# A fused two-layer transformer with routed experts: another order of calls in the front of the program

**Trace summary.** The page is one execution under the profiler, slowest core; times in us unless marked ns, Lnnn a source line. Parts: engine busy times, 40 slices in busy tenths (PEclk is TensorE's granted clock), DMA queues, the critical chain, the costliest instruction groups (busy, mean ns, idle before and its releaser), DMA issues. The chain is left out here.

```text
span 869.1 us, 18264 instructions
## 1 busy us (share of the span) xinstructions
PE 767.5 (88%) x5453; PEld 609.0 (70%) x5453; DVE 714.4 (82%) x2164; ACT 674.7 (78%) x1451; POOL 366.3 (42%) x384
## 2 busy tenths in 40 slices
PE   3789999999999999999999999998567888888883
PEld 1468778777777787877778777876435677777772
DVE  4867787888889888988888888886654899999996
ACT  2457678878887986987887798785555899999994
POOL 2000010142433523324243352355353578888888
PEclk9969999999999999999999999998678999999998
DMA  7031210221302222132130220201017964555441
GB/s 256 18 93 54 73 50 26 80 68 49 129 25 74 74 80 92 51 97 74 52 120 26 74 98 7 68 32 67 26 67 207 243 189 156 177 160 172 136 130 47
DMA packets 50976, 80.77 MB, mean 93 GB/s; under 512 B 8954, under 2 KB 27838, under 8 KB 50880
## 3 DMA queue, kind: packets, MB, share of 16 engines
q1 hardware_dynamic: 39392, 52.69, 20.6%
q0 software_dynamic: 9984, 25.29, 8.2%
q10 hardware_dynamic: 1504, 1.64, 0.6%
HBM read 49.57 MB, written 32.11 MB: 94 GB/s over the span
## 5 line engine op out<-in xcount | busy, mean ns | idle before, releaser
L3388 POOL TENSOR_TENSOR R<-rstd,mhalf 128x4 f32<-128x4 f32 x16 | 20.0, 1249 | 288.3 <-DVE rstd L1921 288.3
L3556 POOL DMA_INDIRECT out<-G_y,Gid x80 | 88.4, 1105 | 19.8 <-issue 13.7
L1261 PE MATMUL bank<-E2T,G_Sh 128*128 (+1 forms) x320 | 72.0, 272 | 22.3 <-DVE G_Sl L3364 22.2
L561 PE MATMUL bank<-X,PT 128*128 128x257 f32 x320 | 83.3, 398 | 1.7 <-DVE X L1965 1.5
L3431 POOL DMA_INDIRECT rrec<-R,pos x64 | 68.0, 1062 | 33.2 <-issue 23.2
L1863 ACT ACTIVATE G_S<-bank,e1b,e1s 128x256 f32<-128x256 f32 x160 | 81.2, 563 | 0.6 <-PE bank L1249 0.6
L1249 PE MATMUL bank<-G_T,E1T 128*128 128x256 f16 x640 | 77.7, 273 | 0.7 <-issue 0.6
L3422 POOL DMA_INDIRECT hrec<-HN,pos x64 | 65.9, 1030 | 29.3 <-issue 16.3
L3549 POOL TENSOR_TENSOR rstd<-rstd,mhalf 128x2 f32<-128x2 f32 x40 | 63.9, 1597 | 22.0 <-DVE rstd L3343 14.5
L1261 PE MATMUL bank<-E2T,G_Sl 128*128 (+1 forms) x320 | 72.0, 272 | 0.0
L781 PE MATMUL bank<-E2T,Sh 128*128 128x256 f16 x256 | 62.8, 288 | 6.6 <-DVE Sl L2105 3.6
(11 more groups left out here) (370 smaller groups left out, 2512.1 us busy)
## 6 DMA issues: line engine op xcount, KB each, us to landing
G_r<-rrec SPq DMA_DIRECT2D x40, 258.0 KB
G_h<-hrec SPq DMA_DIRECT2D x40, 257.0 KB
XT<-in_xT SPq DMA_DIRECT2D x16, 512.0 KB
X<-in_x SPq DMA_DIRECT2D x16, 512.0 KB, 5.8
e1n<-in_ew SPq DMA_DIRECT2D x8, 512.0 KB
e2n<-in_ew SPq DMA_DIRECT2D x8, 512.0 KB, 3.7
rrec<-rpad SPq DMA_DIRECT2D x18, 129.0 KB, 7.6
hrec<-hpad SPq DMA_DIRECT2D x18, 128.5 KB, 7.3
```

The lines of the kernel that those rows point to most:

```text
L561: last = pe.matmul(bk[:, 0:D + 1], PT[b % 2][:, o:o + P], X[b % 2][:, k, :], start=k == 0, stop=k == i)
L1261: last = pe.matmul(banks[j][:, 0:D], x[w % NGB][:, f, j * P:(j + 1) * P], E2T[:, expert_of[w], f, :], start=k == 0, stop=k == 2 * FC - 1)
L3556: pool.indirect_dma_start(t["out"], bass.IndirectOffsetOnAxis(Gid[w % NGI][:, j:j + 1], 0), G_y[w % NGY][:, j, :], None, bounds_check=TOK ...
```

**Old kernel.**

| | us |
|---|---|
| runs | 860.26, 870.16, 871.47 |
| median | 870.16 |
| the profiled execution | 870.35 |
| its span | 869.1 |

**Computes.**

```python
q, k = x @ w_q.T + b_q, x @ w_k.T + b_k                 # L0: 16 wide, causal softmax over 512
x = layernorm(x + softmax(mask(q @ k.T / 4)) @ x)
x = layernorm(x + x @ (ternary(weight) * scale).T)
q, k, v = split(x @ qkv_w)                              # L1 attention, all 512 tokens of a batch
a = ssim_like(mean, variance and covariance of q, k)    # one number a token
a = a + conv(relu(groupnorm(conv(a))))                  # one "ODE" step along the sequence
w = softmax(sigmoid(a), axis=tokens)
ch = sigmoid(relu(x.mean(tokens) @ ch_w1 + ch_b1) @ ch_w2 + ch_b2)
x = layernorm(x + (w * v * ch) @ proj_w + proj_b)
h = layernorm(x) * gamma + beta                         # L1 ffn
shared = silu(h @ q1(shared_w1).T) @ q1(shared_w2).T    # q1: ternary weights times a row scale
p = softmax(h @ router_w.T); e, g = argmax(p), max(p)   # one of 8 experts a token
x = layernorm(x + shared + g * (silu(h @ q1(expert_w1[e]).T) @ q1(expert_w2[e]).T))
```

**Modification.** The lists of all five engines are permuted, in the front alone: in the calls of batches 0 to 3, in the loop body and in the end. Each call, its operands, its waits and its buffers stay as they were, and so does the back. A few calls cross the border of a pass of the loop (on TensorE `down(2g-5, 0)` ahead of a pass became `down(2g-3, 0)` at the end of the one before; on GpSimd the loop body now starts with other scatters). The branches `if g == 0`, `if g == 8` and `if g == 9` are never taken in the loop. Of some 2,250 lines of diff these are the ones at the start, in SyncE's and GpSimd's lists, and at the end:

```diff
--- before.py
+++ after.py
@@ -419,32 +419,32 @@
         load_e2(1)
         load_x(2)
         load_xT(2)
+        load_xT(3)
+        load_x(3)
         pad_rows()
-        load_xT(3)
         one_e1(0)
         for g in range(2, 8):
             if g == 0:
                 load_e1(0)
-                load_e2(0)
             load_xT(2 * g)
-            load_x(2 * g - 1)
             load_x(2 * g)
             one_e2(g - 2)
+            load_x(2 * g + 1)
+            if g == 0:
+                load_e2(0)
+            load_xT(2 * g + 1)
             if g == 0:
                 load_small()
-            load_xT(2 * g + 1)
-            if g == 0:
                 load_e1(1)
-            one_e1(g - 1)
-            if g == 0:
                 load_tiny()
                 load_e2(1)
+            one_e1(g - 1)
+            if g == 0:
                 pad_rows()
 
-        load_x(15)
-        one_e1(7)
         one_e2(6)
         one_e2(7)
+        one_e1(7)
@@ -909,34 +909,36 @@
         pe.wait_ge(s["vset"], 4)
 
         proj(0)
+        score(0, 0)
         w0sum()
+        score(0, 1)
+        score(0, 2)
         map_et0(0)
-        for i in range(4):
-            score(0, i)
+        score(0, 3)
+        nmrow(0)
         w0T()
-        nmrow(0)
         for i in range(4):
             scoreT(0, i)
-        pv(0, 0)
-        pv(0, 1)
+        for i in range(4):
+            pv(0, i)
         map_et1(0)
-        pv(0, 2)
-        pv(0, 3)
...
-        one_et0(6)
-        gate2(14)
-        down(11, 0)
+        dqk(14, 1)
         down(11, 1)
-        dqk(14, 1)
+        dqk(14, 2)
         x1T(15, 0)
-        dqk(14, 2)
         dqk(14, 3)
-        x1T(15, 1)
         hT(12, 0)
         hT(12, 1)
+        x1T(15, 1)
         fuse(14)
         one_et1(6)
         ffn(15, 0)
+        one_dg(6)
...
@@ -1197,17 +1198,18 @@
         logits(15)
         up(14, 0)
         rank(15)
-        up(14, 1)
+        for i in range(1, 4):
+            up(14, i)
         counts()
-        up(14, 2)
-        one_et1(7)
-        up(14, 3)
         down(14, 0)
         down(14, 1)
-        for i in range(4):
+        for i in range(3):
             up(15, i)
+        one_et1(7)
+        up(15, 3)
         down(15, 0)
         down(15, 1)
+        one_dg(7)
 
 
         expert_of = {}
@@ -1524,281 +1526,282 @@
 
         qk(0)
         map_r0(0)
-        map_r1(0)
         nmr_(0)
-        W0T_()
         for i in range(4):
             exp(0, i)
-        x1c(0, 0)
-        x1c(0, 1)
         map_E0(0)
-        x1c(0, 2)
+        map_r1(0)
+        W0T_()
+        for i in range(3):
+            x1c(0, i)
         qk(1)
         x1c(0, 3)
...
@@ -2507,791 +2510,799 @@
 
         for i in range(3):
             map0(0, i)
+        qklo(0)
         rest(0)
+        max_(0, 0)
+        map0(0, 3)
+        rest(1)
+        map0(0, 4)
+        max_(0, 1)
+        rest(2)
+        max_(0, 2)
+        rest(3)
+        max_(0, 3)
+        rest(4)
+        rest(5)
         map1(0, 0)
-        rest(1)
-        map0(0, 3)
-        rest(2)
-        map0(0, 4)
-        qklo(0)
-        rest(3)
-        max_(0, 0)
-        rest(4)
+        rest(6)
         map1(0, 1)
-        max_(0, 1)
...
-        x3(13, 0)
-        chw(14, 2)
-        router(11, 6)
-        one0(7, 0)
-        ve2(12)
+            chw(2 * g, 3)
+            qks(2 * g, 1)
+            one1(g - 1, 0)
+            y(2 * g - 3, 1)
+
+        one1(6, 1)
+        y(11, 2)
+        one1(6, 2)
...
@@ -3466,65 +3477,74 @@
         step(pool.tensor_copy(ebase[:], expert_first[:]))
         assert n[0] == NCONST
 
-        for i in range(3):
-            power1(i)
-        gnr(0)
-        hid(0)
-        power2(0)
-        power1(3)
+        power1(0)
+        power1(1)
         for g in range(2, 8):
-            for i in range(1, 4):
-                rsc(2 * g - 6, i)
-            rsc(2 * g - 5, 0)
+            power1(2 * g - 2)
+            hsc(2 * g - 5, 0)
+            hsc(2 * g - 5, 1)
+            hid(2 * g - 4)
+            gnr(g - 2)
+            rsc(2 * g - 6, 0)
+            hsc(2 * g - 5, 2)
+            hsc(2 * g - 5, 3)
+            rsc(2 * g - 6, 1)
+            power2(2 * g - 4)
+            power1(2 * g - 1)
+            rsc(2 * g - 6, 2)
+            rsc(2 * g - 6, 3)
             power2(2 * g - 3)
-            hid(2 * g - 3)
-            for i in range(1, 4):
+            for i in range(3):
                 rsc(2 * g - 5, i)
             hsc(2 * g - 4, 0)
-            power1(2 * g)
+            rsc(2 * g - 5, 3)
             hsc(2 * g - 4, 1)
-            gnr(g - 1)
             hsc(2 * g - 4, 2)
+            hid(2 * g - 3)
             hsc(2 * g - 4, 3)
-            hsc(2 * g - 3, 0)
-            hid(2 * g - 2)
-            power2(2 * g - 2)
-            hsc(2 * g - 3, 1)
-            hsc(2 * g - 3, 2)
-            rsc(2 * g - 4, 0)
-            hsc(2 * g - 3, 3)
-            power1(2 * g + 1)
-
-        for i in range(1, 4):
-            rsc(10, i)
+
+        power1(14)
+        gnr(6)
+        rsc(10, 0)
+        hsc(11, 0)
+        rsc(10, 1)
+        rsc(10, 2)
+        power2(12)
+        hsc(11, 1)
+        hsc(11, 2)
...
```

More of the change, by code:

```diff
@@ L956, in pe_program @@
         map_et1(1)
+        score(2, 2)
         x1T(1, 1)
-        score(2, 2)
         score(2, 3)
@@ L1742, in act_program @@
-        for i in range(4):
-            hn(12, i)
-        one_r0(7)
-        T1h_(15, 0)
-        one_r1(6)
-        PS_(14)
+        sq3(12, 1)
+        x1c(15, 2)
+        sq3(12, 2)
+        sq3(12, 3)
+        gexp(14)
+        one_E0(6)
+        x1c(15, 3)
+        hn(12, 0)
+        PS_(14)
+        hn(12, 1)
+        hn(12, 2)
+        T1h_(15, 0)
+        hn(12, 3)
+        one_r1(6)
+        HT_(12, 0)
+        T1h_(15, 1)
+        sq3(13, 0)
+        HT_(12, 1)
         sq3(13, 1)
-        T1h_(15, 1)
@@ L1750, in act_program @@
-        HT_(12, 0)
-        HT_(12, 1)
         one_E1(6)
         Mh_(14)
+        sq3(13, 2)
+        one_s(6)
         sq2(15, 0)
-        one_s(6)
-        one_s(7)
         sq2(15, 1)
+        sq3(13, 3)
         silu(12, 0)
+        sq2(15, 2)
+        sq2(15, 3)
         Sh_(12, 0)
         silu(12, 1)
-        sq2(15, 2)
         Sh_(12, 1)
-        sq2(15, 3)
         silu(12, 2)
+        for i in range(4):
+            x2s(15, i)
         silu(12, 3)
         Sh_(12, 2)
+        TTh_(15, 0)
@@ L1808, in act_program @@
         HT_(14, 0)
-        one_E0(7)
+        one_E1(7)
         HT_(14, 1)
-        hn(15, 0)
-        hn(15, 1)
+        for i in range(4):
+            hn(15, i)
+        one_r0(7)
         rexp(14)
-        hn(15, 2)
-        hn(15, 3)
         HT_(15, 0)
@@ L2522, in dve_program @@
+        rest(8)
         map1(0, 2)
[L2523 to L2546 removed]
@@ L2547, in dve_program @@
-        bn0(0, 1)
+        rest(9)
+        rinv(0, 0)
+        rest(10)
+        x1(0, 0)
+        rest(11)
+        rinv(0, 1)
+        rest(12)
+        bn0(0, 0)
+        rest(13)
+        x1(0, 1)
+        rest(14)
+        rest(15)
+        rinv(0, 2)
+        rest(16)
+        bn0(0, 1)
+        map1(0, 3)
+        rest(17)
+        mv_(0, 0)
+        rinv(0, 3)
+        rest(18)
+        x1(0, 2)
+        x1(0, 3)
+        map1(0, 4)
         rest(19)
         bn0(0, 2)
-        rinv(0, 3)
+        mv_(0, 1)
@@ L2567, in dve_program @@
         qklo(1)
-        for i in range(40, 44):
+        rest(40)
+        T1l_(0, 0)
+        rest(41)
+        rest(42)
+        max_(1, 0)
+        for i in range(43, 46):
             rest(i)
-        T1l_(0, 0)
-        for i in range(44, 48):
+        max_(1, 1)
+        for i in range(46, 50):
             rest(i)
-        max_(1, 0)
-        rest(48)
-        max_(1, 1)
-        rest(49)
         T1l_(0, 1)
@@ L2579, in dve_program @@
         map0(0, 6)
-        for i in range(3):
-            map0(1, i)
+        map0(1, 0)
+        map0(1, 1)
+        guard(0, 0)
+        map0(1, 2)
         x2(0, 0)
@@ L2727, in dve_program @@
         x1(3, 3)
-        bn0(3, 2)
-        guard(0, 9)
-        for i in range(3):
-            x3(0, i)
-        one0(0, 6)
+        x3(0, 0)
+        x3(0, 1)
+        bn0(3, 3)
+        x3(0, 2)
+        x3(0, 3)
+        mv_(3, 3)
         chw(2, 0)
-        x3(0, 3)
+        qks(2, 0)
         chw(2, 1)
-        mv_(3, 1)
+        ve2(0)
+        x3(1, 0)
+        chw(2, 2)
+        x2p(2)
+        qks(2, 1)
+        chw(2, 3)
+        one1(0, 0)
         for g in range(2, 8):
             if g == 0:
-                for i in range(3):
-                    map0(0, i)
-            qks(2 * g - 2, 0)
-            if g == 0:
-                rest(0)
-            bn0(2 * g - 1, 3)
+                rest(0)
+                map0(0, 0)
+                map0(0, 1)
+                rest(1)
+                map0(0, 2)
+                rest(2)
+            qklo(2 * g)
+            one1(g - 2, 1)
+            y(2 * g - 5, 2)
+            one1(g - 2, 2)
+            if g == 0:
+                rest(3)
```

(288 more changed lines are left out.)

1010 lines of the change are left out of this document (415 added, 595 removed).

**Effect.** The edit cost 1.4% of the run time.

| | before | changed |
|---|---|---|
| median of 10 runs, us | 866.16 | 877.60 |
| lowest and highest, us | 860.26 to 871.47 | 874.63 to 885.95 |
| the profiled execution, us | 870.35 | 878.41 |
| its span, us | 869.1 | 877.1 |

The ratio is 1.0137, with a 95% interval of 1.0096 to 1.0177: the permuted lists cost 11.4 us by the medians, 8 us between the two profiled executions. The forecast was 861 us.

What follows compares the result with a forecast made beforehand. The prediction took TensorE to bound the front, with room mainly at its two ends and the back unchanged. 870 less 1 (loop), 4 (start) and 4 (end) gave 861 us, in a range of 848 to 873 us.

Steps and rivals of the forecast that it cites:

- TensorE sets the pace of the front: Middle of the front: TensorE busy 73.4 of 75 us at clock 1.00, VectorE 64.5, ScalarE 62.6; at most 1.6 us winnable.
- the loop's term: Loop of the front: about 10 us over six passes at most, mostly small hand-overs any order has; 1 us gain counted.
- Every call was moved only a few places: Front's loop: reason given against VectorE's new order delaying TensorE; slower by over 2% got 0.06.
- the rival: Loop: VectorE puts a call TensorE needs behind a waiting one; 2 us more in six passes, 882 us; over 2% slower 0.06.
- The start was to win 4 us: First 60 us: three score calls of batch 0 ahead of the weight transposes fill most of a 5.5 us wait; 4 us gain.
- The end of the front was to win 4 us: From 620 to 660 us: part of TensorE's 4.3 and 3.6 us waits goes, serial chain stays; 4 us gain, clock included.

Runs made afterwards that it cites:

- the transposed rows later: The changed kernel with two neighbouring ScalarE loop calls swapped, rexp(2g-4) ahead of HT(2g-3, 1): 873.02 us, 1.0094 of the kernel before.

**Why the prediction was wrong.**

The main cause first: the changed order of the calls inside the loop makes the passes of two batches longer from the second one measured on. With the loop's order alone changed the kernel took 875.1 us, 1.0103 of the kernel before (1.0037 to 1.0170), or 8.9 us more by that ratio; with the written-out start alone changed it took 0.9980 (0.9952 to 1.0008), with the end of the front alone changed 0.9997 (0.9970 to 1.0024). The time goes where TensorE has finished the router logits and VectorE is not told: their signal comes 4.7 us behind the matmul's recorded end, in five of the loop's six passes. In the one pass where it came 0.7 us behind, the changed order took 70.8 us from batch 5 to batch 7, where the kernel before took 71.5; the four measured passes with the late signal took 74.6 us on average, where the kernel before took 72.3. The back was not touched and lost nothing that shows: the 8.0 us between the two profiles stand there from its tenth group to its end.

- **TensorE sets the pace of the front: right, and read too narrowly.** From 73.4 us busy in 75 the prediction took that some 1.6 us in 75 was all there was to win, and so gave the loop 1 us of gain. The same number says how much can be lost: where TensorE is idle less than 2 us in a pass of 72, a wait that comes new has hardly any idle time to hide in, and it comes in every pass. This is the step that failed, the loop's term in the sum. The term was -1 us, and the loop alone measured +8.9 us.
- **"Every call was moved only a few places": the reason that kept the loss at 6 chances in 100.** The prediction did name a way to a slower kernel, a call that TensorE needs behind one that itself waits, 2 us a pass in six passes, 882 us in all, and turned it down for this reason. The wait came in that form: VectorE's `qks` stands behind its wait for the router logits, and TensorE waits 1.9 us for it in five passes; the kernel took 877.6 us. But VectorE's order alone doesn't make it, and there the rival was incomplete. In the first of the six passes the same two calls stand in the same order, the signal came after 0.7 us, and TensorE didn't wait; and with `qks` moved ahead of the logits the kernel still took 878.0 us. What the rival lacked is the late signal, which costs 3.2 us a pass where TensorE's listed wait is 1.9 us: VectorE sits idle for 3.7 to 3.9 us, and what it owes TensorE next comes late too.
- **The start was to win 4 us, since the scores of batch 0 would fill a wait of 5.5 us: the wait only changed its name.** The transposes of the first expert weight no longer wait, but the first score call, now ahead of them, waits 5.0 us for VectorE's copy of the keys: in both orders TensorE waits for VectorE here. With the start alone changed the kernel took 0.9980 of its time (0.9952 to 1.0008): between 4 us less and 1 us more, 2 us less at the middle.
- **The end of the front was to win 4 us: none came.** Of the two waits that the term rested on, the one of 4.3 us ahead of the transposes of the normalized rows is 5.2 us now, released by another row of VectorE; the one of 3.6 us for the low halves of the shared expert reads 6.7 us, but the kernel before had another of 3.0 us at the same call, so that sum hardly changed. They belong to the serial chain through the last batches, which this order of the calls did not shorten.
- **What the long pass is made of.** Two passes of the changed kernel next to each other, the first with the signal 0.7 us late and the second with it 4.7 us late, run alike on TensorE for 5.9 us behind the start of the projection of batch 5 and of batch 7; 11 us behind it the second is 3.3 us late, and it stays 3.0 to 3.3 us late to its end. So within one kernel the whole excess of a pass arises at the late signal. Five times 3.2 us is 16 us, an estimate that takes the fifth to cost as much as the first: more than the 11.4 us that the kernel lost by the medians. By this estimate the new order would, without the late signals, have been some 5 us faster than the old one; no run took the delay away, so this is not shown. Putting one ScalarE call back (`rexp`, with the table load ahead of it) cut it to 1.4 us and the wait to 0.7 us, and the passes with the late signal took 73.6 us, 2.0 us more than the first pass of that kernel; other waits that came with this edit, in the first pass too, took 0.8 us a pass of what it had won.
- **What stays open.** What holds the signals wasn't found. Two neighbouring TensorE calls swapped back, or TensorE's order behind the logits put back, left the delay at 4.4 to 4.7 us; ScalarE's order changes it (4.7, 3.8 and 1.4 us in three orders). GpSimd's scatters are the rival that no run tested: of all the calls between the projection and the logits' end they are what differs between that first pass and the second, where the late signal came 1.4 us after the last of eight scatters in a row; in the kernel before, whose logits are signalled at once, the last scatter ended 2.6 us ahead of the logits' end. That they are not the whole cause is what the run with `rexp` put back says, where the logits' signal came while the scatters still ran. No run put back one engine's whole list either.
- **The clock added a part.** TensorE's granted clock is 1.00 in all five passes of the kernel before. These are the five of the changed kernel, from projection to projection, and a stretch of 4 us out of the fourth (its length, the busy times of TensorE, its weight loads, VectorE, ScalarE and GpSimd, then the clock):

```profile
155.39:226.21 70.82, 70.36 (x490) 56.00 (x489) 62.19 (x192) 59.72 (x136) 24.36 (x23) 1.00 0.23 73
226.21:300.26 74.05, 71.08 (x491) 55.95 (x489) 62.28 (x192) 59.84 (x136) 25.10 (x24) 1.00 0.23 72
300.26:374.40 74.14, 71.85 (x491) 56.83 (x489) 62.19 (x192) 59.67 (x136) 25.12 (x24) 0.98 0.23 72
374.40:450.42 76.02, 73.76 (x491) 57.75 (x489) 62.55 (x192) 59.90 (x136) 25.14 (x24) 0.96 0.23 70
450.42:524.66 74.24, 71.81 (x490) 56.84 (x489) 62.33 (x192) 60.01 (x136) 25.11 (x24) 0.98 0.23 72
```

```profile
386.00:390.00 4.00, 4.00 (x20) 3.00 (x19) 3.63 (x16) 2.01 (x3) 0.00 (x0) 0.50 0.00 0
```

The second pass has the late signal, TensorE's wait of 1.9 us and the full clock, and takes 74.05 us: the clock isn't what makes the pass long. In the fourth the clock fell to 0.50 from 386 to 390 us, behind TensorE's 1.9 us wait that ended at 383.23, and that pass took 2 us more than its neighbours. With `rexp` put back the clock stayed at 1.00 through these passes, and they took 73.6 us.

**What to carry to other kernels.**

On a stretch where the leading engine is busy 97% or more, a new order of the same calls has next to nothing to win and every pass to lose; ask what it can cost, times the number of passes, before what it can bring. The wait that one sees is not the whole price of a late hand-over: here 1.9 us on TensorE stood for 3.2 us a pass. To find the price, compare passes of one kernel that differ in that one thing, and not only the average over all passes, since one short pass of 70.8 us and four of 74 to 76 us look like five of 73.9. To find where a permutation of five lists costs, cut them at the borders of the loop and give one part at a time the new order; that split the time in three runs where five edits inside the loop had not.

**What the runs showed of the hardware.**

TensorE's signals can come several microseconds behind the recorded end of their matmul, in a bunch. In the changed kernel the signals of five calls whose records end from 377.00 to 381.31 us all came between 381.69 and 381.96 us; it repeated in each of five passes with 4.7 to 4.8 us for the first of them, came 0.7 us late in the loop's first pass, and the same matmul in the kernel before was signalled 0.02 us after its end. The kernel before has a shorter delay at another call: transposes of L573, the ones of `x1T`, ended at 374.76 us and were signalled at 376.12, 1.4 us later, in each of five passes. The delay depends on what the other engines' lists do: in the changed loop 4.7 us, 3.8 us with the transposed rows later, 1.4 us with `rexp` back, both moves of one ScalarE call. What holds the signals wasn't found. The Trainium skill, "Perfetto Trace Analysis", section "Tensor Engine Instruction (MATMUL, LD_WEIGHTS)", says that the recorded end of a matmul is an estimate from its size and that the semaphore is raised once PSUM has acknowledged the writes. By that, a matmul's row doesn't tell when its consumer may start, and the trace agrees: a row's end and its signal lay 0.02 us apart in one kernel and 4.7 us in the other.
